# Routing weights of a mixture of experts spread over partitions by a DMA broadcast instead of matmuls

## What was changed

- Once the routing weights of a sequence are final, TensorE transposes them (two transposes instead of four, and no split into two parts), ScalarE copies them into `cws`, and two DMAs store them into a DRAM tensor `cw_rows`, one row of 512 tokens per expert.
- From there 16 DMAs per sequence read 2 pairs each, with every row repeated over 64 partitions, into a ring of 4 blocks (`cwb`). All are issued by the sync engine's queue, in one fixed order with the loads of `x` and the store of the result.
- The matmuls of `weights`, the tiles `stair` and `CW` and the split on VectorE are gone. The two banks that they used go to the up product, which has four banks in place of two, and TensorE issues it four pairs ahead in place of two.
- ScalarE writes silu back into the bank that it read; VectorE weights it from there against `cwb`. The bank is free when the weighted product is made, no longer when silu has read it.
- The last projections, the routing steps and the transposes of the weights stand one to four slots earlier; experts are paired n with n + 32, and `sz` has two buffers.

```diff
-HIDS = 3
+BLOCKS = 4
...
-        stair = sb("stair", [P, E, F], F32R)
         minus_half = sb("minus_half", [P, J])
 
         XH, XL = sb("XH", [P, 2, T], F32R), sb("XL", [P, 2, T], F32R)
-        CW = sb("CW", [P, 2, T], F32R)
+        cws = sb("cws", [P, J // 2, P])
+        cwb = sb("cwb", [P, BLOCKS, 2, T])
...
-        hid, prod = sb("hid", [P, HIDS, T]), sb("prod", [P, DEPTH, T])
+        spare, prod = sb("spare", [P, 2, T]), sb("prod", [P, DEPTH, T])
...
-        U_BANK, C_BANK, Y_BANK = (3, 4), (5, 6), 7
-
-        C_LEAD = 2
...
-                "outp": [19, 22, 24, 30], "xnt": [15], "tok": [20, 21, 21, 23], "cwt": [33]}
+                "outp": [19, 22, 24, 30], "xnt": [15], "tok": [19, 20, 20, 21], "cwt": [29]}
...
-                "xn": [15], "xl": [16], "keep": [21], "dt": [24], "dt_exp": [25], "dt_rest": [32], "route": [24, 25],
-                "sigmoid": [24, 26, 27, 28, 29, 29, 30, 30]}
+                "xn": [15], "xl": [16], "keep": [21], "dt": [22], "dt_exp": [23], "dt_rest": [31], "route": [22, 23],
+                "sigmoid": [23, 24, 25, 26, 27, 27, 28]}
...
-                fin_step.wait_previous(sp, b)
-                sp.dma_start(x_res[:, :, :], dram_at(x_view, b)).then_inc(xres_landed, 16)
...
+            def load_residual(b):
+
+                sp.dma_start(x_res[:, :, :], dram_at(x_view, b)).then_inc(xres_landed, 16)
+
+            def store_weights(b):
+
+                cw_kept.wait(sp, b)
+                kept = cw_rows[bass.ds(b % 2, 1), :, :].rearrange("a e (k j t) -> (a j) e k t", k=J // 2, j=2)
+                for j in range(2):
+                    sp.dma_start(kept[j], cws[j * E:(j + 1) * E, :, :]).then_inc(cw_stored.sem, 16)
+                cw_stored.wait(sp, b)
+
+            def spread_weights(b, blocks):
+
+                for i in blocks:
+                    if i >= BLOCKS:
+                        prod_ready.wait(sp, b, 2 * (i - BLOCKS) + 1)
+                    else:
+                        prod_ready.wait_previous(sp, b, 2 * (i - BLOCKS) + 1 + NP)
+                    kept = cw_rows[bass.ds(b % 2, 1), :, :].rearrange("a (h q) t -> (a h) q t", h=2)
+                    pairs = kept[:, 2 * i:2 * i + 2, :].rearrange("h q t -> h (q t)")
+                    sp.dma_start(cwb[:, i % BLOCKS, :, :].rearrange("p q t -> p (q t)"),
+                                 pairs.unsqueeze(0).to_broadcast([F, 2, 2 * T])).then_inc(cwb_landed[i % BLOCKS], 16)
+
+            def window(b, done, following, loading):
+
+                spread_weights(b, range(BLOCKS, BLOCKS + 2))
+                if done is not None:
+                    finish(done)
+                load_residual(b)
+                spread_weights(b, range(BLOCKS + 2, 11))
+                if loading is not None:
+                    load(loading)
+                spread_weights(b, range(11, NP // 2))
+                if following is not None:
+                    store_weights(following)
+                    spread_weights(following, range(BLOCKS))
+
+            cw_stored.start(sp)
...
-            with sp.Fori(0, NB - 2) as b:
-                load(b + 2)
-                finish(b)
-            finish(NB - 2)
+            store_weights(0)
+            spread_weights(0, range(BLOCKS))
+            for b in range(NB):
+                window(b, b - 1 if b else None, b + 1 if b + 1 < NB else None, b + 2 if b + 2 < NB else None)
...
-            pool.memset(stair[:, :, :].rearrange("p e f -> p (e f)").bitcast(F32), 0.0).then_inc(s_stair, 1)
-
-            def make_stair(n):
-                pool.wait_ge(s_stair, n + 1)
-                pool.affine_select(out=stair[:, :, :], in_=stair[:, :, :].bitcast(F32), compare_op=ALU.not_equal,
-                                   fill=1.0, base=-n * E, pattern=[[-1, E], [0, F]], channel_multiplier=1)\
-                    .then_inc(s_stair, 1)
...
-                if not first(b):
-                    gate_ready.wait_previous(act, b - 1)
-                act.activation(at(CW, b), bank_of("cwt")[:, :], ACT.Copy).then_inc(cw_kept.sem, 1)
+                cw_stored.wait_previous(act, b)
+                act.activation(cws[:, :, :].rearrange("p k t -> p (k t)"), bank_of("cwt")[:, 0:J // 2 * P], ACT.Copy)\
+                    .then_inc(cw_kept.sem, 1)
...
-                    after(prod_ready, act, b, p - HIDS)
-                    act.activation(hid[:, p % HIDS, :], bank[U_BANK[p % len(U_BANK)]][:, :], ACT.Silu).then_inc(u_read.sem, 1)
+                    hid = bank[U_BANK[p % len(U_BANK)]]
+                    act.activation(hid[:, :], hid[:, :], ACT.Silu).then_inc(u_read.sem, 1)
...
-                    yield WHEN["sigmoid"][3 + J]
-                    route_step.wait(dve, b, J + 6)
-                    filled["cwt"].wait_previous(dve, b)
-                    dve.tensor_copy(cw_cat[:, :, 0, :].bitcast(F32R), sig[:, :, :]).then_inc(cw_part.sem, 1)
-                    cw_part.wait(dve, b, 0)
-                    dve.tensor_tensor(cw_cat[:, :, 1, :], sig[:, :, :], cw_cat[:, :, 0, :], ALU.subtract).then_inc(cw_part.sem, 1)
-                    cw_part.wait(dve, b, 1)
-                    dve.sem_inc(route_step.sem, 1)
...
-                c_filled.wait(dve, b, p)
-
+                i = p // 2
+                if p % 2 == 0:
+                    dve.wait_ge(cwb_landed[i % BLOCKS], b * (NP // 2 // BLOCKS * 16) + 16 * (i // BLOCKS + 1))
                 after_low(dve, b, p)
-                dve.tensor_tensor(prod[:, p % DEPTH, :], hid[:, p % HIDS, :], bank[C_BANK[p % len(C_BANK)]][:, :], ALU.mult)\
+                dve.tensor_tensor(prod[:, p % DEPTH, :], bank[U_BANK[p % len(U_BANK)]][:, :], cwb[:, i % BLOCKS, p % 2, :],
+                                  ALU.mult)\
...
-                cw_part.wait(pe, b)
-                for j in range(J):
-                    last = pe.transpose(bank_of("cwt")[:, j * P:(j + 1) * P],
-                                        cw_cat[:, j, :, :].rearrange("p a e -> p (a e)"), ident[:, :])
+                route_step.wait(pe, b)
+                for k in range(J // 2):
+                    last = pe.transpose(bank_of("cwt")[:, k * P:(k + 1) * P],
+                                        sig[:, 2 * k:2 * k + 2, :].rearrange("p j e -> p (j e)"), ident[:, :])
...
-                after(u_read, pe, b, p - len(U_BANK))
+                if p >= len(U_BANK):
+                    prod_ready.wait(pe, b, p - len(U_BANK))
+                elif p:
+                    prod_ready.wait_previous(pe, b, p - len(U_BANK) + NQ)
+                else:
+                    u_read.wait_previous(pe, b)
...
-            def weights(b, p):
-
-                after(prod_ready, pe, b, p - len(C_BANK))
-                pe.matmul(bank[C_BANK[p % len(C_BANK)]][:, :], stair[:, 2 * p:2 * p + 2, :].rearrange("p e f -> p (e f)"),
-                          at(CW, b), start=True, stop=True).then_inc(c_filled.sem, 1)
...
-        "w_up": a["L0_ffn_W_up"].transpose(1, 0, 2).reshape(D, E * F),
-        "w_down": a["L0_ffn_W_down"].reshape(E // 2, 2 * F, D).transpose(1, 0, 2).reshape(2 * F, (E // 2) * D),
+        "w_up": a["L0_ffn_W_up"].reshape(2, E // 2, D, F).transpose(2, 1, 3, 0).reshape(D, E * F),
+        "w_down": a["L0_ffn_W_down"].reshape(2, E // 2, F, D).transpose(2, 0, 1, 3).reshape(2 * F, (E // 2) * D),
...
```

More of the change, by code:

```diff
@@ L50, in wait_previous, with build @@
         eng.wait_ge(self.sem, b * self.per + (k + 1))
-def build(nc, x, w_proj, w_out_t, conv_w, rows, w_up, w_down, ws_up, ws_down, out):
+def build(nc, x, w_proj, w_out_t, conv_w, rows, w_up, w_down, ws_up, ws_down, cw_rows, out):
     NB, T, D = x.shape
@@ L115, in build @@
         xh, xl = sb("xh", [P, T], F32R), sb("xl", [P, T], F32R)
-        sz = sb("sz", [P, J, DI])
+        sz = sb("sz", [P, 2, J, DI])
         btd = sb("btd", [P, J, BTD])
@@ L132, in build @@
         wsum, wrec = sb("wsum", [P, J]), sb("wrec", [P, J])
-        cw_cat = sb("cw_cat", [P, J, 2, E])
         smask = sb("smask", [P, 2, P])
@@ L149, in build @@
         bank = [ctx.enter_context(nc.psum_tensor(f"bank{i}", [P, 512], F32)) for i in range(8)]
-        U_BANK, C_BANK, Y_BANK = (3, 4), (5, 6), 7
-        C_LEAD = 2
+        U_BANK, RING_BANK, Y_BANK = (3, 4, 5, 6), (0, 1, 2), 7
         SCAN = [("conv", g) for g in range(G)] + [("bc", 0), ("cum", 0)] + [("between", j) for j in range(J)]
@@ L198, in bank_of @@
         def bank_of(name, k=0):
-            return bank[place[name, k] % RING]
+            return bank[RING_BANK[place[name, k] % RING]]
         def wait_bank(pe, b, name, k=0, alone=False):
@@ L230, in build @@
         s_setup = sem("setup_made")
-        s_stair = sem("stairs_made")
         s_passed = sem("lone_waits_passed")
@@ L247, in build @@
         grown_ready, decay_ready = signal("decay_from_start_ready", 1), signal("decay_ready", J)
-        da_step, cw_part = signal("da_step_done", 3), signal("cw_part_done", 2)
+        da_step = signal("da_step_done", 3)
         biased_ready, top8_ready = signal("biased_ready", 1), signal("top8_ready", J)
```

(31 more changed lines are left out.)

## The program it belongs to

```python
    biased = aff + expert_biases
    _, idx = jax.lax.top_k(biased, TOP_K)
    sel = jnp.take_along_axis(aff, idx, axis=1)
    w = jax.nn.sigmoid(sel)
    w = w / (jnp.sum(w, axis=-1, keepdims=True) + 1e-08)
    cw = jnp.zeros((T, E), dtype=x.dtype).at[jnp.arange(T)[:, None], idx].add(w)
    h = jax.nn.silu(jnp.einsum('td,edf->etf', xf, W_up))
    y = jnp.einsum('etf,efd->etd', h, W_down)
    routed = jnp.einsum('etd,te->td', y, cw)
...
    xn = _layernorm(x, axis=-1)
    s = _L0_attn_ref(xn, ...)
    g = _silu(_L0_ffn_ref(xn, ...))
    x = x + s * g
```

## The kernel as it stood

| | |
|---|---|
| median of 3 runs | 697.05 us (696.56 to 697.17) |
| the profiled execution | 695.22 us, span 693.5 us |
| TensorE busy | 608.5 us (88%) |
| VectorE busy | 547.4 us (79%) |
| ScalarE busy | 437.8 us (63%) |
| GpSimd busy | 416.6 us (60%) |
| granted TensorE clock, mean | 0.97 of full |
| DMA over the span | 11.56 MB, mean 17 GB/s |

### Its profile

How to read it: one execution, slowest core, us unless ns; L and a number is a source line. 1 busy time by engine, 2 the same in 40 slices (tenths; PEclk the granted TensorE clock), 3 DMA queues, 4 the chain that set the end, 5 groups by cost and what they waited for, 6 DMA issues and landing times.

```text
span 693.5 us, 13175 instructions
## 1 busy us (share of the span) xinstructions
PE 608.5 (88%) x2872; PEld 485.0 (70%) x2872; DVE 547.4 (79%) x1128; ACT 437.8 (63%) x839; POOL 416.6 (60%) x413
## 2 busy tenths in 40 slices
PE   0268999799988999889998899979998899997996
PEld 0256887578866888568876688758885688866885
DVE  5879969788778968689686996878877896897763
ACT  1748557684758648485575856667474855777544
POOL 8357664765647666367465666376564675656473
PEclk9779999999999999999999999989999999998999
DMA  5300100001000010000000010000100000010000
GB/s 203 107 0 1 32 1 1 16 0 30 0 10 7 0 30 0 17 0 12 19 0 17 0 30 0 0 16 0 30 0 17 15 0 0 0 32 0 2 1 15
DMA packets 14671, 11.56 MB, mean 17 GB/s; under 512 B 992, under 2 KB 13472, under 8 KB 14624
## 3 DMA queue, kind: packets, MB, share of 16 engines
q1 hardware_dynamic: 13968, 10.88, 4.9%
q10 hardware_dynamic: 656, 0.24, 0.1%
HBM read 9.02 MB, written 2.10 MB: 16 GB/s over the span
## 4 chain that ended last, share of the span: by engine, by line
PE 50%; issue 19%; POOL 12%; DVE 12%; ACT 5%; DVEq 1%; POOLq 1%; ACTq 0%
PE bank L1007 12%; PE bank L1009 11%; PE bank L1008 11%; PE bank L1146 6%; POOL spread_hi L496 3%; DVE prod L943 3%; PE bank L1110 3%; POOL spread_lo L496 3%; POOL pl L361 2%; DVE x_tok L750 2%; DVE pl L361 2%; ACT hid L678 2%; POOL yg L531 1%; PE bank L1119 1%; PE bank L1094 1%
## 5 line engine op out<-in xcount | busy, mean ns | idle before, releaser
L943 DVE TENSOR_TENSOR prod<-hid,bank 128x512 f32<-128x512 f32 x256 | 173.2, 678 | 70.0 <-ACT hid L678 43.8
L361 POOL TENSOR_TENSOR pl<-prod,ph 128x512 fp32r<-128x512 f32 x112 | 152.4, 1368 | 88.2 <-ACT ph L687 78.2
L687 ACT ACTIVATE ph<-prod 128x512 fp32r<-128x512 f32 x224 | 140.2, 629 | 69.1 <-DVE prod L943 57.5
L678 ACT ACTIVATE hid<-bank 128x512 f32<-128x512 f32 x256 | 151.3, 596 | 30.8 <-PE bank L1009 29.4
L361 DVE TENSOR_TENSOR pl<-prod,ph 128x512 fp32r<-128x512 f32 (+1 forms) x152 | 124.4, 822 | 3.0 <-ACT ph L687 1.8
L1146 PE MATMUL bank<-CW,stair 128*128 (+1 forms) x256 | 104.8, 415 | 20.6 <-DVE prod L943 20.1
L1007 PE MATMUL bank<-pl,dn_hi 128*128 128x512 f32 (+1 forms) x264 | 107.6, 408 | 9.7 <-DVE pl L361 5.5
L1007 PE MATMUL bank<-XL,up_hi 128*128 (+2 forms) x264 | 115.1, 436 | 0.3 <-ACT hid L678 0.3
L1008 PE MATMUL bank<-XH,up_lo 128*128 (+2 forms) x264 | 105.6, 400 | 0.0
L1009 PE MATMUL bank<-XH,up_hi 128*128 (+2 forms) x264 | 105.5, 400 | 0.0
L1008 PE MATMUL bank<-ph,dn_lo 128*128 128x512 f32 (+1 forms) x264 | 104.1, 394 | 0.0
(11 more groups left out here) (152 smaller groups left out, 1010.6 us busy)
## 6 DMA issues: line engine op xcount, KB each, us to landing
x_tok<-x SPq DMA_DIRECT2D x8, 256.0 KB, 2.9
x_res<-x SPq DMA_DIRECT2D x8, 256.0 KB, 3.0
out<-S SPq DMA_DIRECT2D x8, 256.0 KB, 2.7
decay<-w_up SPq DMA_DIRECT2D x2, 512.0 KB, 7.3
decay<-w_down SPq DMA_DIRECT2D x2, 512.0 KB, 5.0
xc<-w_up SPq DMA_DIRECT2D x1, 512.0 KB, 8.5
hid<-w_up SPq DMA_DIRECT2D x1, 512.0 KB, 9.3
prod<-w_down SPq DMA_DIRECT2D x1, 512.0 KB, 9.9
```

The source lines that it names most:

```text
L361: eng.tensor_tensor(pl[0:n, p % DEPTH, :], prod[0:n, p % DEPTH, :], ph[0:n, p % DEPTH, :].bitcast(F32), ALU.subtract).then_inc(low_ready[l ...
L678: act.activation(hid[:, p % HIDS, :], bank[U_BANK[p % len(U_BANK)]][:, :], ACT.Silu).then_inc(u_read.sem, 1)
L687: act.activation(ph[0:n, p % DEPTH, :], prod[0:n, p % DEPTH, :], ACT.Copy).then_inc(high_ready["act"].sem, 1)
L943: dve.tensor_tensor(prod[:, p % DEPTH, :], hid[:, p % HIDS, :], bank[C_BANK[p % len(C_BANK)]][:, :], ALU.mult)\
```

## On the chip

The kernel now needs 9.8% more time.

The kernel became slower: 765.13 us (763.34 to 765.83) against 696.8 us, a ratio of 1.0978 with an interval of 1.0956 to 1.1. The forecast was 663 us.

A forecast was written before the change was run, and what follows sets the result against it. The prediction took TensorE to bound the pairs of experts, busy 75.1 of 80 us. From 697 us it took 40 for the matmuls removed and shorter waits, and added 6 at the start: 663 us, range 643 to 695.

The forecast's parts named there:

- Four banks let silu run further ahead, which takes some of the short waits: In the pairs of experts: four banks for the up product remove some short waits; no size of its own given.
- 256 matmuls at 0.235 us, 5 us per sequence gained: In the pairs: removing the weight-spreading matmuls frees 60 us of TensorE, about 7.5 per sequence; 5 counted, 40 us in all.
- milder rivals: At each sequence's start: late first blocks, 3 to 5 us each, clock falling in gaps; about 700 us; slower overall 0.14.
- The start loses 6 us: At kernel start: first weights pass through DRAM unhidden, about 2.5 us to store and 5 to read, some 6 us lost.
- DMA keeps up: In each sequence: 16 blocks of 512 KB, 112 GB/s, expected to keep up, with about 15 us per block.
- The rival named: In each sequence: broadcast reads at 90 GB/s make VectorE wait; 93 us per sequence, about 760 us; slower overall 0.14.

## Looking back

### Why the prediction was wrong

The forecast was 663 us; the kernel went from 696.8 to 765.1 us. The main cause: silu is written back into the bank of the up product, so the bank is free only when VectorE has weighted it, and the in-order TensorE stands in front of the next up product, with down products queued behind. Giving silu a bank of its own, with the DMA broadcast and all slots left as changed, took the kernel from 765.1 to 698.3 us, 67 us less. TensorE's waits for the weighting in front of up products were 77.6 us in the changed kernel; in that run they are 18.2 us behind silu. That run also halves the lead of the up product, from four pairs to two, and puts the transposes of the gate behind two up products in place of four, so these are counted in it.

That 67 is so near to the 68 us lost is chance. By the weightings of the profiled executions the own bank brings 51.4 us between the second and the last weighting of seven sequences, and there the kernel is then 13.9 us faster than before; from the last weighting of a sequence to the first of the next it is still 23.4 us slower, all seven together. In the changed kernel, putting one of the moved slots back took 25.3 us off these same steps (the third point below); in the kernel with its own bank that was not run.

- **"Four banks let silu run further ahead, which takes some of the short waits": this step failed.** The number of banks was read and their lifetime was not. With four banks held until the weighting, the up product issued at position p waits for the weighting of pair p; with two banks held until silu it waits for the silu of pair p, one engine earlier. The kernel before also had a matmul that waited for that weighting, but behind the three matmuls of the up product, and for 20.1 us in all. The position of the wait in TensorE's order changed, and the forecast gave it no price.
- **The moved slots (last projections, routing, time steps and transposes of the weights, up to four slots earlier) had no term in the sum.** Put back alone in the changed kernel (transposes of the weights at slot 31), they brought it to 721.4 us, 44 us less. In slots 21 to 23 TensorE has no down product to issue. The table loads of the exponent and of silu and the routing steps now fall there and delay the very weighting that it waits for at slot 24. With silu in its own bank the same slots cost 15 us (698.3 against 683.1 us). The two causes overlap, so 67 and 44 must not be added.
- **At the end of a sequence one of these slots was shown by itself.** Moving only the rest of the time steps back behind the last `pl` gave 748.7 us, 16 us less; the steps from the last weighting of a sequence to the first of the next fell from 10.1 to 6.5 us, before 6.3.
- **"256 matmuls at 0.235 us, 5 us per sequence gained": nearly right between the ends of a sequence, and the ends took it back.** With silu in its own bank and the old slots the kernel took 683.1 us. From the second to the last weighting a sequence then takes 67.1 us in the mean, before 71.4: 4.4 us gained, though no run separates the matmuls taken away from the other parts of the change in it. But from the last weighting to the first of the next it takes 8.7 us in place of 6.3, and from the first to the second 5.4 in place of 3.4, so that the whole sequence still takes 81.2 us ((606.0 - 37.7) / 7). The first of these two holds a wait of VectorE for the first block of weights, 2.6 to 3.2 us each time; the second holds the wait of 4.5 to 5.5 us, before 2.5 to 2.7, in which the trace shows VectorE's loop jumping back and a load of instructions, while the packets of the blocks are still running. The forecast had the late first block among its milder rivals, at 3 to 5 us, and not in its sum. The last sequence, which makes no weights for a next one, went from 80.6 to 75.1 us.
- **"The start loses 6 us": wrong in sign.** The first weighting came at 40.8 us in the changed kernel, 4.0 us sooner, though VectorE did wait 5.2 us for its block. The routing at the start is shorter: one cast of `cw_cat`, which took 2.31 us there before beside GpSimd's work and 0.29 us in the sequences behind, and a subtraction are gone. Which part brought the rest wasn't tried.
- **"DMA keeps up": right for the changed kernel.** 128 blocks of 512 KB landed in 3.6 to 7.7 us, median 4.0, and VectorE waited for them 5.5 us in all (with the own bank and the old slots 23.8 us). The traffic rose from 17 to 105 GB/s, and the weighting went from 678 to 681 ns. The Trainium skill, page "SBUF — State Buffer", section "SBUF: two separate sides", says that DMA and engines use separate ports and cannot slow each other; that pair of numbers agrees. The rival named, slow reads at 90 GB/s with about 760 us, had nearly the right time for a wrong reason.

The loss of 66 us between the profiled executions of the changed kernel and of the one with its own bank for silu lies so: 51.4 us from the second to the last weighting of seven sequences, 8.6 us from the first to the second (behind the transposes of the gate, which now follow four up products), 2.9 us from the last to the first of the next, 2.8 us in the last sequence and 0.2 us at the start. What stays open is how much of this the halved lead of the up product brought, and what the moved slots would cost without the rest of the change.

### What to carry to other kernels

Count a buffer by how long it is held and by what an in-order engine has queued behind its wait, not by how many there are: doubling the banks while holding each for one more engine cost 67 us here, with the longer lead and the later gate that came with it. When work is moved to an earlier slot, look at what the other engines have left to do at that slot, and put chains of small steps behind, not ahead of, the last operands of another engine. And price the ends of a loop's body apart from its middle: in the best form here a sequence became 4.4 us shorter between its second and its last weighting, and as much longer around its start, where the first block is awaited.

### What the runs showed of the hardware

- A VectorE operation with two SBUF operands can wait for GpSimd; the weighting with one operand in PSUM was never seen to. With silu in SBUF and weights in SBUF it took 1006 ns in the mean, median 693, longest 2032; with silu in PSUM and weights in SBUF 681, at most 693. GpSimd's own subtraction for `pl`, which also reads SBUF, had a median of 1678 ns in the first of these kernels, 1297 in the second. The Trainium skill, page "SBUF — State Buffer", section "SBUF: two separate sides", states that VectorE with two SBUF inputs and GpSimd exclude each other for a whole instruction, where GpSimd's reads SBUF; the spread from 621 to 2032 ns agrees. The comparison on `replaced` and `biased`, both in SBUF, shows the same by a mere change of slot: 413 ns in the mean before, 1613 ns in the changed kernel, 413 ns again with the old slots put back. In the stretch where TensorE stood for 3.75 us ahead of an up product, this lengthened VectorE's steps by 1.1 us.
- ScalarE's silu costs no more when it writes PSUM: 583 ns from a bank into the same bank, 596 ns into SBUF before.
- One row of 512 floats per expert read 64 times from DRAM moved at 104 GB/s over the whole kernel (all HBM traffic counted) with the DMA engines about 30% busy.
- TensorE came back from the idle stretch of 3.75 us at the half clock, 1.2 in place of 2.4 GHz (granted clock 0.53 over the 3.5 us behind it): steps of 0.43 us in place of 0.23. Behind the 3.06 us at the end of the same sequence its steps were 0.23 to 0.34 us for some 1.5 us, and 0.43 us from 312.8 on. The clock alone does not explain why 256 matmuls fewer left its busy time unchanged: with silu in its own bank and the old slots the mean granted clock is the same (0.929) and the busy time 577.0 us, not 606.3. What differs is also how often the stream breaks: TensorE's busy time falls into 171 separate stretches in the changed kernel, 108 in that one and 61 before, and behind a break the first step takes 0.33 us at the full clock, not 0.23.
- Each time its loop jumped back to the start (six times) VectorE stood for 2.4 to 2.7 us, before and in the changed kernel, and a load of 8 KB of instructions started about 2 us before it went on. With silu in its own bank and the old slots, where blocks were landing at that moment, it stood for 4.5 to 5.5 us. No run shows that the one delays the other.
